# Earlier weight pairs, a store in eight pieces, and a split layer norm between the projections and the first feed-forward stage

### Which function is being tuned?

```python
q, k, v = x @ Wq.T, x @ Wk.T, x @ Wv.T        # per sequence of 2048, 16 heads of 64
q, k = elu(q) + 1, elu(k) + 1
KV  = einsum('bshd,bshe->bhde', k, v)
out = einsum('bshd,bhde->bshe', q, KV)
z   = einsum('bshd,bhd->bsh', q, k.sum(axis=1))
x   = layernorm(x + (out / (z + 1e-6)) @ Wo.T)
h   = silu(x @ wg.T) * (x @ wu.T)             # wg, wu, wd: int32 / 127, 3072 x 1024
x   = layernorm(x + h @ wd.T)
```

### What does the change do?

All 24 pairs are now made within tiles 2 to 7: four in tile 2, five each in tiles 3 and 4, three in tile 5, four in tile 6, three in tile 7. The three separate buffers of the late pairs fall away. Of the first eight query norms on VectorE, one moves from tile 5 to tile 4, one from tile 6 to tile 7, and one from tile 7 into the passage, after its second chunk. KV Wo of the second sequence is stored in eight pieces of 256 KB, two at a time after chunks 1 to 4, where it was one store of 2 MB after chunk 4; the loads of the first two weight blocks move from after chunk 4 to after chunks 5 and 6. The layer norm is cut in two functions, statistics and result, and in the passage another VectorE step is placed between the two. The diff, with "..." where lines are left out:

```diff
-PAIR_AFTER = {2: (2, 5, 8, 10), 3: (2, 5, 8, 10), 4: (2, 5, 8, 10),
-              5: (1, 4, 6), 6: (1, 4, 6), 7: (1, 3, 5)}
-NPAIR = 21
-
-NORM_IN = {4: (0,), 5: (1, 2), 6: (3, 4, 5), 7: (6, 7)}
+PAIR_AFTER = {2: (1, 4, 7, 10), 3: (1, 3, 6, 8, 10), 4: (1, 3, 6, 8, 10),
+              5: (1, 3, 6), 6: (0, 2, 4, 6), 7: (0, 2, 4)}
+
+NORM_IN = {4: (0, 1), 5: (2,), 6: (3, 4), 7: (5, 6)}
...
-        wst_l = at("wst_l", 64, [128, D], F32)
-        wbf_l = at("wbf_l", 68, [128, 7, 512], BF16)
-        w_tmp_l = at("w_tmp_l", 75, [128, 2, 2, 512], BF16)
...
-            r = 2 * (k % 2) + i
-            return wst_l[:].bitcast(I32) if r == 3 and k >= NPAIR else wst_slot(r, False)
+            return wst_slot(2 * (k % 2) + i, False)
...
 
         def w_block(k):
-            return wbf_b if k % 2 else wbf_a if k < NPAIR else wbf_l
+            return (wbf_a, wbf_b)[k % 2]
...
                     e.wait_ge(pool_w, 6 + 2 * k)
-                if k >= NPAIR and k % 2:
-                    e.wait_ge(*done("K", NT - 1, 3))
...
                     e.wait_ge(*xt_cast(NT - 1, 3))
                 else:
-                    e.wait_ge(pool_pair, NPAIR)
-                    e.wait_ge(dve_pair, NPAIR)
+                    e.wait_ge(pool_pair, NBLK)
+                    e.wait_ge(dve_pair, NBLK)
...
-            def store_a():
-                for i in (NJ - 2, NJ - 1):
-                    e.wait_ge(*freed("A", 1, i))
-                e.dma_start(scr_a[:], a_mat1[:].rearrange("p a b -> p (a b)")).then_inc(d_as, 16)
+            def store_a(i):
+                e.wait_ge(*freed("A", 1, i))
+                e.dma_start(scr_a[:, i * D:(i + 1) * D], a_mat1[:, i, :]).then_inc(d_as, 16)
...
-                e.wait_ge(d_as, 16)
+                e.wait_ge(d_as, 16 * NJ)
...
-                for g in {5: (0,), 6: (1, 2), 7: (3,)}.get(t, ()):
+                for g in {5: (0, 1), 6: (2,), 7: (3,)}.get(t, ()):
...
@@ -558,16 +549,12 @@
                 if c + 2 < CPS:
                     load_x(c + 2)
                 send_ln1(c)
-                if NPAIR + c < NBLK:
-                    if NPAIR + c + 2 < NBLK:
-                        load_pair(NPAIR + c + 2)
-                    store_pair(NPAIR + c)
+                for i in {1: (0, 1), 2: (2, 3), 3: (4, 5), 4: (6, 7)}.get(c, ()):
+                    store_a(i)
                 if c >= CPT:
                     load_q(CPS + c - CPT)
-                if c == CPT:
-                    store_a()
-                    load_block(0, 0)
-                    load_block(0, 1)
+                if c in (5, 6):
+                    load_block(0, c - 5)
             for m in range(3):
...
-            def layer_norm(n, src, out):
+
+            def ln_stats(n, src):
                 st = stats[:, n % 4, :]
                 e.bn_stats(st[:, 0:6], src[:, 0:512]).then_inc(dve_bn, 1)
                 e.bn_stats(st[:, 6:12], src[:, 512:1024]).then_inc(dve_bn, 1)
@@ -987,11 +975,14 @@
                 e.bn_aggr(st[:, 12:14], st[:, 0:12]).then_inc(dve_bn, 1)
                 e.wait_ge(dve_bn, 3 * n + 3)
                 e.tensor_scalar_add(st[:, 14:15], st[:, 13:14], EPS_LN).then_inc(dve_var, 1)
+
+            def ln_result(n, src, out):
+                st = stats[:, n % 4, :]
                 e.wait_ge(pool_rstd, n + 1)
                 e.tensor_scalar(out, src, st[:, 12:13], st[:, 15:16],
                                 ALU.subtract, ALU.mult).then_inc(dve_ln, 1)
 
-            def out_fin(t, c):
+            def out_sum(t, c):
                 g = CPS * t + c
                 p, u = place["O", t, c]
...
@@ -1000,20 +991,28 @@
                 e.scalar_tensor_tensor(x, ps[p][:], 1.0, x, ALU.mult, ALU.add
                                        ).then_inc(pair_free[p], 1)
                 e.wait_ge(pair_free[p], u + 1)
+                ln_stats(ln_no["O", t, c], x)
+
+            def out_norm(t, c):
+                g = CPS * t + c
                 if g >= NLN:
                     e.wait_ge(d_lt[g % NLN], 16 * (g // NLN))
                     e.wait_ge(d_ls[g % NLN], 16 * (g // NLN))
                 elif g == 0:
-                    e.wait_ge(act_pair, NPAIR)
-                    e.wait_ge(d_wbf[0], 16 * ((NPAIR + 1) // 2))
-                layer_norm(ln_no["O", t, c], x, ln1_bf[:, g % NLN, :])
+                    e.wait_ge(act_pair, NBLK)
+                    e.wait_ge(d_wbf[0], 16 * NBLK // 2)
+                ln_result(ln_no["O", t, c], x_f32[:, g % 2, :], ln1_bf[:, g % NLN, :])
+
+            def out_fin(t, c):
+                out_sum(t, c)
+                out_norm(t, c)
...
-                layer_norm(ln_no["D", t, c], y, y)
+                ln_stats(ln_no["D", t, c], y)
+                ln_result(ln_no["D", t, c], y, y)
...
                         normalise(g, step)
-            out_fin(0, 0)
+            out_sum(0, 0)
             kvt_fin(1)
+            out_norm(0, 0)
             q_fin(5, 0)
-            pair_sums(NPAIR)
-            out_fin(0, 1)
+            out_sum(0, 1)
             q_fin(5, 1)
-            pair_sums(NPAIR + 1)
-            out_fin(0, 2)
+            out_norm(0, 1)
+            for step in range(NORM_STEPS):
+                normalise(CPS - 1, step)
+            out_sum(0, 2)
             q_fin(5, 2)
-            pair_sums(NPAIR + 2)
-            out_fin(0, 3)
+            out_norm(0, 2)
+            out_sum(0, 3)
             q_fin(5, 3)
-            out_fin(0, 4)
+            out_norm(0, 3)
+            out_sum(0, 4)
             q_fin(6, 0)
-            out_fin(0, 5)
+            out_norm(0, 4)
+            out_sum(0, 5)
             q_fin(6, 1)
-            out_fin(0, 6)
+            out_norm(0, 5)
+            out_sum(0, 6)
             q_fin(6, 2)
-            out_fin(0, 7)
+            out_norm(0, 6)
+            out_sum(0, 7)
             q_fin(6, 3)
+            out_norm(0, 7)
...
-                if k in (NPAIR, NPAIR + 1):
-                    e.wait_ge(*done("K", NT - 1, 3))
...
                             pair_casts(pair_at(t, 2 * CPT + c))
             q_exp(5, 0)
-            pair_casts(NPAIR)
             q_exp(5, 1)
             a_fin(1, 0)
             a_fin(1, 1)
-            pair_casts(NPAIR + 1)
             a_fin(1, 2)
             a_fin(1, 3)
             q_exp(5, 2)
             a_fin(1, 4)
-            pair_casts(NPAIR + 2)
...
             for c in range(CPS):
                 rstd("O", 0, c)
-                if NPAIR + c < NBLK:
-                    pair_sums(NPAIR + c)
```

More of the change, by code:

```diff
@@ L314, in w_quarters @@
         def w_quarters(k):
-            tmp = w_tmp if k < NPAIR else w_tmp_l
-            return w_out(k, 3), w_out(k, 4), tmp[:, k % 2, 0, :], tmp[:, k % 2, 1, :]
+            return w_out(k, 3), w_out(k, 4), w_tmp[:, k % 2, 0, :], w_tmp[:, k % 2, 1, :]
         def ring(b):
```

### What did one profiled run look like?

The page is one execution under the profiler, slowest core; times in us unless marked ns, Lnnn a source line. Parts: engine busy times, 40 slices in busy tenths (PEclk is TensorE's granted clock), DMA queues, the critical chain, the costliest instruction groups (busy, mean ns, idle before and its releaser), DMA issues.

```text
span 1435.9 us, 21423 instructions; the slowest of 8 cores (1424.5 to 1435.9 us)
## 1 busy us (share of the span) xinstructions
PE 1389.4 (97%) x6564; PEld 630.6 (44%) x6564; DVE 1032.2 (72%) x1402; ACT 478.4 (33%) x725; POOL 568.0 (40%) x442
## 2 busy tenths in 40 slices
PE   6999999997969999999999999999999999999998
PEld 2444444443424444444444444444444444444443
DVE  2755676897757988766689886769998765777533
ACT  4425454543315544000455510035542002455200
POOL 3715554774107777210455520035552112444200
PEclk9999999998989999999999999999999999999999
DMA  9976889788986886684475448536553742544121
GB/s 300 326 232 211 245 254 273 222 248 207 274 245 211 238 269 205 189 207 129 149 241 168 144 144 195 156 129 176 176 169 129 188 136 96 176 155 154 45 70 66
DMA packets 132640, 270.89 MB, mean 189 GB/s; under 512 B 74800, under 2 KB 74800, under 8 KB 132272
## 3 DMA queue, kind: packets, MB, share of 16 engines
q1 hardware_dynamic: 127920, 261.13, 61.6%
q10 hardware_dynamic: 4608, 8.39, 1.7%
HBM read 195.04 MB, written 57.67 MB: 176 GB/s over the span
## 4 chain that ended last, share of the span: by engine, by line
PE 82%; DMA 6%; DVE 5%; issue 3%; SPq 2%; POOL 1%; ACT 0%; DVEq 0%; POOLq 0%; ACTq 0%
PE ps L716 36%; PE ps L750 22%; PE ps L641 15%; PE ps L707 6%; DMA x_f<-x 2%; DMA w_stage<-wk 1%; DMA ring_a<-scr_gu 1%; PE ps L770 1%; PE ps L804 1%; PE ps L668 1%; DMA q_fm<-q_ld 1%; DVE texp L914 1%; PE ps L761 1%; SPq L440 1%; DMA out<-outb 1%
## 5 line engine op out<-in xcount | busy, mean ns | idle before, releaser
L716 PE MATMUL ps<-ln1T,ring_a 128*128 128x512 bf16 x1024 | 242.9, 380 | 0.0
L1328 ACT ACTIVATE snap_g<-ps 128x512 f32<-128x512 f32 x144 | 86.0, 597 | 420.7 <-PE ps L716 420.7
L1503 POOL TENSOR_TENSOR stats<-stats,consts 128x1 f32<-128x1 f32 x64 | 35.1, 548 | 440.5 <-DVE stats L989 431.5
L716 PE MATMUL ps<-ln_sum,ring_a 128*128 128x512 bf16 x768 | 187.9, 380 | 11.8 <-DVE ln1T L1024 8.2
L750 PE MATMUL ps<-wd_sb,h_a 128*128 128x512 bf16 x744 | 165.6, 379 | 0.0
L750 PE MATMUL ps<-wd_sb,h_b 128*128 128x512 bf16 x744 | 165.6, 379 | 0.0
L716 PEld LDWEIGHTS ps<-ln1T,ring_a 128*128 128x128 bf16 x1024 | 100.5, 98 | 121.9 <-issue 3.1
L716 PE MATMUL ps<-ln1T,ring_b 128*128 128x512 bf16 x512 | 121.0, 379 | 0.0
L716 PEld LDWEIGHTS ps<-ln_sum,ring_a 128*128 128x128 bf16 x768 | 74.0, 98 | 106.6 <-issue 21.9
L641 PE MATMUL ps<-wq_sb,xT 128*128 128x512 bf16 x512 | 115.3, 383 | 4.3 <-DVE x_f L1000 3.4
L1494 POOL TENSOR_TENSOR snap_g<-snap_g 128x512 f32<-128x512 f32 x48 | 60.8, 1267 | 143.7 <-ACT snap_g L1328 143.7
(11 more groups left out here) (128 smaller groups left out, 2109.2 us busy)
## 6 DMA issues: line engine op xcount, KB each, us to landing
ring_a<-scr_gu SPq DMA_DIRECT2D x64, 896.0 KB, 5.3
ring_b<-scr_gu SPq DMA_DIRECT2D x32, 896.0 KB, 5.6
x_f<-x SPq DMA_DIRECT2D x32, 512.0 KB, 5.3
out<-outb SPq DMA_DIRECT2D x31, 512.0 KB, 2.9
wst<-wgi SPq DMA_DIRECT2D x24, 512.0 KB, 6.3
wst_w<-wdi SPq DMA_DIRECT2D x24, 512.0 KB, 7.1
scr_gu<-wbf_b SPq DMA_DIRECT2D x12, 896.0 KB, 8.5
scr_gu<-wbf_a SPq DMA_DIRECT2D x11, 896.0 KB, 6.1
```

The source lines that it names most:

```text
L716: mm = e.matmul(out, ring(n)[:, W_PART[i], j * 128:(j + 1) * 128], ln_operand(i, j), start=(j == 0 and not add), stop=(j == 3), skip_group ...
L1328: e.activation(snaps(b)[:, i, :], bank, AF.Copy).then_inc(act_snap, 1)
L1503: e.tensor_tensor(st[:, 15:16], st[:, 14:15], consts[:, 1:2], ALU.pow).then_inc(pool_rstd, 1)
```

### How fast was the old version?

| | |
|---|---|
| median of the timed runs | 1436.18 us |
| profiled execution, its own time | 1437.49 us |
| profiled execution, span of the slowest core | 1435.9 us |
| spans of the eight cores | 1424.5 to 1435.9 us |
| TensorE busy | 1389.4 us (97%) |
| VectorE busy | 1032.2 us (72%) |
| ScalarE busy | 478.4 us (33%) |
| GpSimd busy | 568.0 us (40%) |
| HBM read, written | 195.04 MB, 57.67 MB |
| chain that ended last, TensorE / DMA / VectorE | 82% / 6% / 5% |

### What was expected?

The prediction took TensorE, busy for 97% of the span, to bound the kernel. From 1436 us it took 20 us won in the passage and added 3 us for the projections: 1419 us, between 1411 and 1430 us.

### Faster or slower?

Run time stayed within half a per cent, down by 0.38%.

The changed kernel took 1431.81 us (median of 10 runs) against 1436.34 us for the kernel before (10 runs); the ratio is 0.9962, 95% interval 0.9952 to 0.9973. That is about 5 us, where 17 us were forecast. The profiled execution took 1429.91 us, its slowest core (core 2) 1428.4 us. In some executions of every kernel here, the one before included, two or more cores ran at a lower granted clock and the time was at least 12 us longer; the times, differences and medians by stage of the experiments leave such executions and cores out, and stand in place of the recorded ratios there (0.9899 to 1.0036), which count many of them.

A forecast was written before the change was run, and what follows sets the result against it.

The forecast's parts named there:

- The gain in the passage: Between last tile and first feed-forward product: some 24 us can be won at most, 20 us expected back.
- four gaps of TensorE: Idle times between last tile and first feed-forward product: 7.20 + 0.78 + 3.40 + 8.18, about 19.6 us.
- the one stall it foresaw: In the passage: the query norm placed there, about 4.5 us of VectorE, should cost a stall of about 2 us.
- The cause it gave for the late gaps: Passage's last two gaps: x chunk 7, awaited 12.80 us by VectorE, loads behind A's 2 MB store and two weight blocks.
- The cause it gave for the first gap: Passage's start: VectorE waits 4.91 us for the last even pair's store, whose buffer the norm reuses; KV copy stands behind.
- I charge 3 us: Projections: net cost of three more pairs, one each in tiles 3, 4 and 6, about 1.9 MB moved per pair.
- Fewer norms in tiles 5 and 6 repay part: Projections: fewer query norms there win back part of the three more pairs' cost; no separate size given.
- its other side: Tiles 3 to 6: late pair loads stall ScalarE's casts, exponentials hold TensorE's banks; some 30 us lost, about 1446 us.

### Why was the prediction wrong?

**The gain in the passage: right on the slowest core.** Of the passage between the last projection tile and the first feed-forward product, the prediction named four gaps of TensorE (19.6 us) and their slow matmuls, 24 us in all, and expected 20 us back. On the slowest cores the passage fell from 98.9 to 77.8 us, by 21.1 us; the one stall it foresaw, 2 us behind the query norm in the passage, is there with 1.77 us. By the medians of the cores it fell by 15.3 us: the slowest core, from which the gaps were read, had the longest passage of the eight.

**The cause it gave for the late gaps: right.** It blamed the 2 MB store of A (KV Wo of the second sequence) and two weight blocks, queued ahead of the load of the last x chunk, number 7. With only that store in eight pieces, the two block loads moved behind them and the wait for the late pair's store set behind the first chunk's statistics, that load landed in 6.5 to 9.6 us instead of 14.3 to 20.8 us, VectorE's wait of 12.80 us for it was gone (the longest left for any x chunk was 3.41 us), and the kernel went from 1435.6 to 1424.6 us.

**The cause it gave for the first gap: right, but one of its two parts was enough.** It credited the earlier stores of all pairs and the KV copy standing ahead of the norm's result. The gap was 5.7 to 7.6 us on the eight cores before. With the late pairs still there, it was 2.9 to 4.0 us with VectorE's order as before but the wait for the store behind the first statistics, and 1.3 to 2.6 us with the new order. With all pairs stored earlier and the old order it was 1.3 us at most: the earlier stores alone take it away.

**The step that failed: "I charge 3 us" for the projections**, which take three more weight pairs (two weight images each, loaded, cast on ScalarE, summed on VectorE and GpSimd, stored). It measured 17.1 us on the slowest core (first attention output group at 343.7 instead of 326.6 us) and 12.5 us by the medians of the cores. This is the main cause of the small outcome, 1431.8 us and not 1419 us: 21 us won in the passage, 17 us lost ahead of it. The feed-forward stages gave 3.5 us that the sum did not have. Three things were missed.

- The price was taken from a mean over 40 us called tile 7 (17 us of them tile 6): VectorE 95% busy, DMA at 0.81. A mean says how full a stretch is and not what happens to one transfer in it. Tile 7 was not where the time went: it grew by 0.7 us by the medians, tile 4 by 4.4 us and tile 5 by 4.9 us. In tile 3 one pair's store took 16.9 us to land, against a median of 5.5 us, and everything behind it on ScalarE stopped for 7.5 us. With the pair loads of tiles 3 and 4 cut to an eighth, the store landed in at most 9.7 us, that wait fell to 0.4 us or less and the longest tile 4 from 55.5 to 49.2 us.
- "Fewer norms in tiles 5 and 6 repay part" had the wrong sign. A query norm taken from tile 5 and put at the end of tile 4 stands in one block of 4.4 us ahead of the K results that free TensorE's banks. With the norm moves on top of the passage's own changes, pairs untouched, tile 5 took 39.4 us instead of 33.9 us and the first attention output group came 5.1 us later. Where in VectorE's list the work stands mattered more here than which tile it is counted in.
- The engines, the DMA queue and the store form a loop: the sums on VectorE and GpSimd release the store, the queue issues it in its turn, its landing releases ScalarE's cast, and ScalarE's list releases VectorE and TensorE. In the full change with that one norm put back, the gap of tile 5 went and tile 6 grew from 29.4 to 35.7 us, and in its trace the norm's transpose, which moved too, stood ahead of a pair's store in the queue (the store was issued 2.8 to 4.0 us after its sums, where it had been 0.2 us at most, and landed later); the kernel stayed at 1431.8 us.

The prediction did name the right mechanism for its other side (late pair loads, ScalarE held in its casts, exponentials behind them, 30 us). It happened, at about half that size, and with the store and not the load as the transfer that ScalarE waited for. Given as an unlikely alternative to 3 us, it belonged into the sum: a fifth pair was to go into tiles that had four, at a DMA share of already 0.81 to 0.89 (180 to 240 us, the eight cores).

The parts compared: pairs and norms moved, with the passage as it was, gave 1438.2 us, 2.5 us more than before (10.7 us lost ahead, 8.0 us won in the passage, by the medians). The pieces and block loads without them gave 10.6 us less than before, and all parts together 5.4 us less. The moves of pairs and norms thus took back about half of what the pieces had won. Open stays what the pieces did and what the moved block loads, which of the fifth pairs costs most, whether it is their number or their spacing (two stores 3.7 us apart), and whether all pairs could be placed in the tiles without loss; none of this was tried.

### What carries over to other kernels?

A large transfer without a deadline (here 2 MB that is read much later) issued ahead of a small urgent one on one queue can delay it (here from 6.5 to 9.6 us to 14.3 to 20.8 us); try cutting it up and putting the pieces where the queue has time, before moving any compute. When work is moved out of a critical passage into a "full but not late" stage, price it by the longest wait that a single transfer or a single in-order list can cause there, not by the mean busy share. And look at what stands directly ahead of the instruction that frees TensorE's buffer, and of a store in the queue's order: 4.4 us more of VectorE there made the next tile 4.4 to 5.9 us longer on every core.

### What did the runs show of the hardware?

- Stores of the same 896 KB landed 5.8 to 16.9 us after their issue within 40 us of one core, and tile 4 of the same program took 46.5 to 55.5 us on the eight cores of one execution. In this stretch, with the DMA share at 0.86 to 0.97, the cores did not share the delay evenly, and the slowest sets the time.
- The same two casts of an x tile on VectorE took 1.28 us at 200.80 us and 4.93 us at 269.48 us (core 2, after), and a pair's subtraction 0.42 or 1.37 us. GpSimd was idle from 200.3 to 203.9 us; it added up K results from 269.21 to 273.86 us, and it made the three sums of a pair from 217.86 to 222.05 us, while both of VectorE's subtractions (218.37 and 219.67 us) took 1.37 us. VectorE's instruction that reads the K result from TensorE's bank took 1.22 to 1.23 us whether GpSimd worked or not (268.34 and 259.55 us). The Trainium skill, in "SBUF — State Buffer", section "SBUF: two separate sides", says that GpSimd and a VectorE instruction in a 2-port mode or with two SBUF inputs contend for a shared port pair, an exclusive lock held for the whole instruction, and not a split of bandwidth. This trace agrees: 1.37 us is about the 1.33 us of one of GpSimd's sums. It makes a pair's sums dearest just where GpSimd does its own three, so a pair moved into a tile costs VectorE up to 2.7 us and not 0.8 us.
